# Routed experts: the four steps of VectorE's search for target rows, one a block over four blocks instead of two a block over two

**Profile.** One profiled execution on the slowest core, in us unless ns is written; L12 is line 12 of the kernel. 1 busy time (PEld: TensorE's weight loads), 2 busy tenths in 40 slices (PEclk: granted clock), 3 DMA queues, 4 the chain that ended last, 5 costly groups with the idle time before them and its releaser, 6 DMA issues.

```text
span 4142.1 us, 72665 instructions
## 1 busy us (share of the span) xinstructions
PE 3583.1 (87%) x26054; PEld 3116.7 (75%) x26054; DVE 3279.9 (79%) x3459; ACT 1971.6 (48%) x2535; POOL 3341.5 (81%) x1502
## 2 busy tenths in 40 slices
PE   3592799966899999999999999999999999999999
PEld 2251788854788888888888888888888888888888
DVE  8537455537888888888888888888898988888887
ACT  1010333333455555555555555555555555565555
POOL 1677455522899998989898999989898989898988
PEclk7796999987999999999999999999999999999999
DMA  9221566676000000000000000000000000000000
GB/s 381 100 103 67 161 185 196 188 272 212 3 5 5 5 5 5 5 5 6 5 5 8 5 5 5 5 5 5 5 5 5 5 5 6 5 7 5 5 5 5
DMA packets 110566, 208.98 MB, mean 50 GB/s; under 512 B 16608, under 2 KB 77280, under 8 KB 110304
## 3 DMA queue, kind: packets, MB, share of 16 engines
q1 hardware_dynamic: 84192, 140.90, 10.4%
q0 software_dynamic: 21504, 59.93, 3.9%
q10 hardware_dynamic: 4608, 4.20, 0.3%
HBM read 183.34 MB, written 107.74 MB: 70 GB/s over the span
## 4 chain that ended last, share of the span: by engine, by line
POOL 34%; issue 34%; PE 1%; DVE 1%; POOLq 0%; ACT 0%; DVEq 0%; ACTq 0%
POOL at_s L1249 30%; POOL at_fall L1231 2%; POOL at_m L1234 1%; POOL at_m L1229 1%; PE at_num L1482 0%; PE at_den L1482 0%; DVE at_s L1168 0%; PE at_work L1460 0%; POOLq L1248 0%; POOL at_hid L1239 0%; DVE at_pv L1168 0%; PE at_work L1470 0%; DVE at_pv L1169 0%; PE at_misc L1508 0%; ACT L1310 0%
## 5 line engine op out<-in xcount | busy, mean ns | idle before, releaser
L1249 POOL TENSOR_TENSOR at_s<-at_s,at_m 128x2048 f32<-128x2048 f32 (+7 forms) x768 | 2506.9, 3303 | 111.4 <-DVE at_s L1169 106.2
L1328 ACT ACTIVATE at_s<-at_s 128x2048 f32<-128x2048 f32 (+7 forms) x768 | 1077.7, 1415 | 1031.0 <-POOL at_s L1249 1030.6
L1482 PE MATMUL at_den<-k_ident,at_s 128*128 128x128 f32 x9216 | 1169.6, 278 | 149.6 <-ACT at_s L1328 93.8
L1482 PEld LDWEIGHTS at_den<-k_ident,at_s 128*128 128x128 f32 x9216 | 1060.6, 144 | 198.2 <-ACT at_s L1328 116.2
L1482 PE MATMUL at_num<-k_ident,at_pv 128*128 128x128 f32 x9216 | 1138.2, 274 | 0.0
L1482 PEld LDWEIGHTS at_num<-k_ident,at_pv 128*128 128x128 f32 x9216 | 1044.2, 142 | 82.3 <-issue 64.5
L1169 DVE TENSOR_TENSOR at_pv<-at_s,at_vp 128x2048 f32<-128x2048 f32 (+7 forms) x512 | 689.6, 1347 | 166.1 <-ACT at_s L1328 161.5
L1169 DVE TENSOR_TENSOR at_s<-at_q,at_kp 128x2048 f32<-128x2048 f32 (+7 forms) x512 | 688.7, 1346 | 42.5 <-ACT at_kp L1298 42.1
L1168 DVE TENSOR_TENSOR at_pv<-at_s,at_vp 128x2048 f32<-128x2048 f32 x256 | 583.1, 2278 | 0.0
L1168 DVE TENSOR_TENSOR at_s<-at_q,at_kp 128x2048 f32<-128x2048 f32 x256 | 580.6, 2268 | 0.0
L1460 PE MATMUL at_work<-k_region,at_xT 128*128 128x512 f32 x784 | 407.8, 646 | 121.7 <-ACT at_k_far L1269 98.0
(11 more groups left out here) (235 smaller groups left out, 3462.2 us busy)
## 6 DMA issues: line engine op xcount, KB each, us to landing
moe_w<-experts SPq DMA_DIRECT2D x256, 384.0 KB
slot_x<-k_region SPq DMA_DIRECT2D x16, 2144.0 KB, 24.9
moe_x<-slot_x SPq DMA_DIRECT2D x256, 134.0 KB, 2.3
cmb_y<-picked SPq DMA_DIRECT2D x32, 768.0 KB, 7.5
at_xT<-xT SPq DMA_DIRECT2D x33, 128.0 KB, 2.1
e_x<-u SPq DMA_DIRECT2D x4, 1024.0 KB, 10.3
picked<-moe_yo,moe_row POOLq DMA_INDIRECT x256, 3.1
xT<-cmb_xT ACTq DMA_DIRECT2D x32, 128.0 KB, 5.8
```

The source lines that it names most:

```text
L1249: nc.gpsimd.tensor_tensor(part(s_slot, c), part(s_slot, c), by_query(m[unit_of(c)][:], c), ALU.subtract).then_inc(sub_done, 1)
L1328: nc.scalar.activation(part(s_slot, c), part(s_slot, c), ACT.Exp, scale=C ** -0.5).then_inc(exp_done, 1)
L1482: ins = nc.tensor.matmul(dst[:, b * P:(b + 1) * P], buf[:, at:at + P], k.ident[:], start=(c in (0, NTRI) and x == 0 and b == 0), stop=Fals ...
```

**Old kernel.**

| what | value |
|---|---|
| median of 3 runs (lowest to highest) | 4143.72 us (4139.19 to 4145.43) |
| profiled execution, its own time | 4143.86 us |
| its span in the trace | 4142.1 us |
| busy share of the span: PE / DVE / ACT / POOL | 87% / 79% / 48% / 81% |
| PE idle before the transposes (L712), put down to the DMA of `moe_x` | 110.7 us |
| POOL idle before the scatters (L699), most of it put down to DVE `moe_row` | 202.7 us |
| in the stretch 520 to 790 us: loads of `moe_x`, their median time to landing | 160, 2.3 us |

**Computes.**

```
T, E, K, HIDDEN, INTER = 4096, 64, 6, 256, 128
x = hidden_states.reshape(-1, HIDDEN)
topk_w, topk_i = lax.top_k(masked_scores, K)
topk_w = topk_w / (topk_w.sum(axis=-1, keepdims=True) + 1e-08)
comb = zeros((T, E)).at[arange(T)[:, None], topk_i].add(topk_w)
h = silu(einsum('th,eih->eti', x, eg_w)) * einsum('th,eih->eti', x, eu_w)
routed = einsum('eti,ehi,te->th', h, ed_w, comb)
```

**Change tried.** A table says at which block of the ring (key) VectorE takes which steps of the search for which half of the ring (1: the second half of the turn before; 0: the first half of this turn). Steps that stood two in a block now stand one in a block, over twice as many blocks. The operations, their number and their order within a search stay the same; the search after the last turn is not touched.

```diff
-                FIND = {0: (1, (0, 1)), 1: (1, (2, 3)), 4: (0, (0, 1)), 5: (0, (2, 3))}
+                FIND = {0: (1, (0,)), 1: (1, (1,)), 2: (1, (2,)), 3: (1, (3,)),
+                        4: (0, (0,)), 5: (0, (1,)), 6: (0, (2,)), 7: (0, (3,))}
```

**Effect.** The kernel needs nearly the same time, 0.42% more.

| | before | after |
|---|---|---|
| median (10 runs each, same chips) | 4148.32 us | 4163.77 us |
| ratio, 95% interval | | 1.0042 (1.003 to 1.0054) |
| profiled execution, its span | 4143.86, 4142.1 us | 4165.6, 4163.9 us |

The account below looks back on a forecast made before the run. TensorE was taken to set the experts' pace, with SyncE's load queue the second bound. 31 x 0.35 = 11 us, plus 2 us at the end, made 13 us on 4143.7: 4157 us, range 4145 to 4172.

Parts of the forecast that it names:

- its other term, the late scatters: At the stage's end: scatters starting two blocks later show some 2 us, added to 11 us from the turns.
- Taking two small steps apart frees nobody.: On VectorE in the experts: separating two steps of 0.18 us each frees no engine anyone waits for; no gain.
- The load of rows 0 to 3 goes out 0.85 us later.: In SyncE's queue: the first half's weight step, now after block 5's gating, releases this load about 0.85 us later.
- 0.5 us of it vanishes in SyncE's waits, 0.35 reaches TensorE.: Per turn: SyncE's waits of 0.86 us absorb about 0.5 us of delay; 0.35 us reaches block 4's stall.
- It reaches block 4's stall; block 0 hardly waits.: On TensorE: rows 0 to 3 land just ahead of block 0's transpose; block 4's stall takes 0.35 us a turn.
- The second half's release, a block later, has slack.: In SyncE's queue: the second half's release moves from block 0 to block 1, still before SyncE gets there.
- Late scatters are borne by their buffers, and cost 2 us at the end.: Scatters start two blocks later, a block being 1.57 us; their buffers bear it, some 2 us shows at stage end.

**Why the prediction was right, and where it was off.**

The forecast was slower by 13 us, with 4157 us in a range of 4145 to 4172; measured were 4163.77 us, ratio 1.0042, 17.4 us.

The main cause of the outcome is the one forecast: the weight step of the first half, a block later, releases the next turn's load of rows 0 to 3 too late for SyncE's queue. With that step alone moved, and the rest of the search in its old blocks, the kernel took 4155.33 us, ratio 1.0025 (1.0013 to 1.0037), 10.4 us. With that step alone put back in the changed kernel, 1.0016 (1.0006 to 1.0026) was left of 1.0042, so 0.0026 or 10.8 us came back. The forecast had 31 turns of 0.35 us for it, 11 us. That the two runs add up to 1.0041 is closer than their intervals warrant.

What the forecast had too small is its other term, the late scatters: 2 us at the end of the stage and nothing in the turns. With the weight step put back they are what is left, 6.6 us (2.5 to 10.8): the end grew by 2.9 us, and the turn from 13.49 to 13.70 us. That covers the gap between 13 and 17.4 us, with a wide interval. What else is left in that kernel, the second half's weight step a block late, kept no load waiting.

Point by point:

- "Taking two small steps apart frees nobody." Held: from 450 to 850 us of the kernel before, TensorE waited for VectorE 0.3 us in all, so there was nothing to gain.
- "The load of rows 0 to 3 goes out 0.85 us later." Right size: SyncE's queue now waits 14.3 us for the weight step in 19 turns, 0.75 us each, where it had not waited for it at all. From the load of rows 4 to 7 to the next load of rows 0 to 3 it is 6.18 us instead of 5.47, 0.71 more.
- "0.5 us of it vanishes in SyncE's waits, 0.35 reaches TensorE." Held for the step alone: with nothing else moved later, SyncE's other waits fell from 17.1 to 7.6 us in the stretch 520 to 790 us, some 0.5 us a turn, and the turn grew by 0.35 us (13.49 to 13.84). In the changed kernel these waits fell only to 13.7 us, SyncE made up 0.22 us between its two loads of rows instead of 0.35, and the turn grew by 0.50 us (to 13.99). What differs between the two kernels is where the other steps stand, which makes the scatters late. With the step moved by a second block, the turn grew by another 1.54 us, a whole block: then no slack was left.
- "It reaches block 4's stall; block 0 hardly waits." The first half held: with the step put back, the stalls ahead of block 4 fell from 34.1 to 23.0 us, 0.36 us a turn (26.5 in the kernel before). The second held in 21 of 31 turns; in the other ten TensorE waited 0.4 to 1.4 us for block 0, as here, where its transpose came 3.67 us after the load:

```profile
579.95 1.79 SPq L843 DMA_DIRECT2D moe_x<-slot_x  x4
...
583.62 0.43 PE L712 MATMUL moe_tr<-k_ident,moe_x 128*128 128x128 f32 x2 [1.02 <-DMA moe_x<-slot_x]
```

  The stalls ahead of block 0 rose from 3.5 to 9.1 us over the stage. It takes no late release for that: with the step put back, and the rows issued as early as before, they were 12.4 us. All ten lie among the 14 turns in which a load of weights (384 KB) was moving beside the rows. A late release without late scatters does less: with the step alone moved, TensorE waited more than 0.3 us for block 0 in five turns, all of them among these 14. In the changed kernel the rows of block 0 landed in 3.0 us (median) in the 14 turns and in 2.2 us in the 17 others, though scatters moved in nearly all of those as well; with the step put back, in 3.7 and 2.2 us. In the kernel before, with most scatters at other times, the same 14 turns had 3.1 us of stalls. The prediction took the median of all loads (2.3 us) for every turn.
- "The second half's release, a block later, has slack." Held: in every turn of the changed kernel the load of rows 4 to 7 went out 0.7 us or more after that step's end.
- "Late scatters are borne by their buffers, and cost 2 us at the end." The end grew by 2.74 us: GpSimd's last eight scatters follow one another, and the first four start later. With the first half's target rows alone late the end grew by 2.9 us as well. That their buffers bear it held: ScalarE waited for a scatter 5 times, 1.1 us in all.

The queue's part has a general form. The Trainium skill (page "DMA: Bandwidth & Descriptors", section "Anatomy of one DMA — SWDGE (gpsimd) path") says that a wait for a semaphore happens on the sequencer that issues the transfer, and that the DMA engines only consume their queues. This case's trace agrees for SyncE: in the 0.75 us that it waited for rows 0 to 3 it issued none of the weights and rows behind them.

What stays open is the size of the late scatters' part, and how it comes about. With the release put back, 1.0016 was left, of which the longer end is 2.9 us. The first half's late rows alone gave 1.0026 (1.0015 to 1.0038), of which the traces show 5 us of some 11; the second half's late rows alone gave 1.0007 (0.9998 to 1.0016), with block 0's stalls up by 6.5 us and block 4's down by 9.4. That rows land late where weights and scatters move beside them is what those stalls suggest. No run took the weights away or moved them, so their share is read from which turns stall and not from an experiment; and with one trace a kernel, how much the scatters add in the turns these runs don't tell.

**What to carry to other kernels.**

Before a producer's step is moved to a later slot because the engine that does it is waited for by nobody, look at what its semaphore releases: here a step of 0.18 us held up a queue of loads in fixed order, and everything behind it. Once the queue waits for that step, the turn is a closed loop (step, load, last load of the turn, the block that needs it, step), and its lengths add up to the turn. Slack read from a list of waits is an upper bound: of 0.86 us a turn some 0.5 took up delay, so the first block of delay cost 0.35 us a turn, and the second all of its 1.54 us. And a load's margin is to be measured against its slow landings (3.7 us here), not against its median (2.3 us); which turns are slow can be seen from what else moves in them.

**What the runs showed of the hardware that was not expected.**

The landing of the same 134 KB load depends on what else is under way. With the weight step put back, the load for block 0 landed in 3.7 us (median) in the 14 turns in which a 384 KB load of weights moved beside it, and in 2.2 us, at most 2.5, in the 17 others, although scatters moved beside it in all but one of those too. In the turn at 686 us rows 0 to 3 were waited for as long as 4.29 us after their issue, where the same turn of the kernel before took 3.72 us. With the second half's scatters two blocks later, and all loads released as before, the stalls for rows 4 to 7 fell from 26.5 to 17.1 us and those for rows 0 to 3 rose from 3.5 to 10.0 in the one trace of each, and the kernel's time did not change measurably (ratio 1.0007, 0.9998 to 1.0016).
